# Raw-x weight blocks in the head, a bf16 copy of matrix two made DRAM to DRAM, and a longer chunk-by-chunk end

## The diff under test

1. Head: the first four blocks of matrix one (`HB = 4`) are loaded into the still empty `U3_` and multiplied with chunks 0 and 1 as they arrive, before any statistics. The eight results are corrected in PSUM by VectorE (`unfold`), with the mean, the inverse deviation and the column sums of the weights, which TensorE takes with 128 narrow matmuls. Blocks 4 and 5 then run on the normalised chunks.
2. Matrix two: every half block is read once by GpSimd's queue as f32 and written to a DRAM tensor in bf16 (`precast`), 64 transfers of 1 MB read and 0.5 MB written: two a step from step 12 of stage 0 on, one in three steps of four in stage 1. Stages 2 and 3 load from the copy. The LoRA columns lie in the second half only.
3. End: `SKEW = 20`. The last 20 blocks run on chunk 2 and then on chunk 3; the last two of them are not loaded twice (`SAME = 2`). The outputs of chunk 2 are formed in the 8 steps after its last unit. The y of chunk 3 is loaded ahead into `U2_` and `U0_`, and added and stored from there.
4. The background passes of stage 0 begin five steps later, in the first pass with 10 steps a chunk instead of 12, and the outputs of chunks 0 and 1 are spread over more steps.

```diff
-SKEW = 8
+SKEW = 20
+SAME = 2
+HB = 4
+FIRST_BG = {0: 6, 1: 1, 2: 1}
+PA = {0: 10, 1: 12, 2: 12}
...
+    for oc in range(OC - SKEW, OC):
+        steps.append((3, ls, "F", oc, (2,)))
+        ls += 1
+    for oc in list(range(OC - SAME, OC)) + list(range(OC - SKEW, OC - SAME)):
+        steps.append((3, ls, "F", oc, (3,)))
+        ls += 1
...
+def build_precast():
+    want = [(oc, kh) for oc in PRE for kh in range(2)]
+    at, n = {}, 0
+    for i, (s, ls, kind, oc, chunks) in enumerate(STEPS):
+        take = 0
+        if s == 0 and ls >= 12:
+            take = 2
+        elif s == 1 and ls % 4:
+            take = 1
...
+            def head():
                 for g in range(NG):
+                    if g % 8 == 0:
+                        t.wait_ge(hw_in[g // 8], 16)
+                        t.wait_ge(hw_in[2 + g // 8], 16)
                     if g % 2 == 0:
+                        t.wait_ge(ux_in[0][g // 2], 16)
+                    for o in range(2):
+                        raw(0, o, 2 * g)
+                        raw(0, o, 2 * g + 1)
+                    head_sums(0, g)
+                    if g == 11:
+                        weight_sums((0, 1), psM[1])
+                for o in (2, 3):
+                    for k in range(KT):
+                        if k % 16 == 0:
+                            t.wait_ge(hw_in[2 * o + k // 16], 16)
+                        raw(0, o, k)
+                t.wait_ge(st_a, 1)
+                weight_sums((2, 3), psM[0])
+                t.wait_ge(z_ev, 2)
+                t.wait_ge(ws_a, 1)
+                for b in range(9):
+                    if b < 8:
+                        t.wait_ge(ux_in[1][b], 16)
+                        for o in (0, 1):
+                            for k in range(4 * b, 4 * b + 4):
+                                raw(1, o, k)
+                    if b == 1:
+                        t.wait_ge(z_ev, 4)
+                    if b > 0:
+                        for o in (2, 3):
+                            for k in range(4 * b - 4, 4 * b):
+                                raw(1, o, k)
+                        head_sums(1, 2 * b - 2)
+                        head_sums(1, 2 * b - 1)
...
+            def unfold(c, o):
+                n = UNIT_OF[("A", c, o)]
                 v.wait_ge(mm_unit, n + 1)
+                v.wait_ge(ws_a, 1 + o // 2)
+                held(v.scalar_tensor_tensor(bank(n)[:], mb[c][:], wsn[:, o:o + 1], bank(n)[:],
                                             ALU.mult, ALU.add))
                 settle()
+                v.tensor_mul(bank(n)[:], bank(n)[:], ib[c][:]).then_inc(fix_ok, 1)
...
+            def end_y(g):
+                zt = grp(U[1], g)
+                held(v.tensor_sub(two(zt), two(zt), both(mb[1])))
+                settle()
+                held(v.tensor_mul(two(zt), two(zt), both(ib[1])))
+                settle()
+                v.wait_ge(y3_in[g], 16)
+                v.tensor_add(y3(g), y3(g), zt).then_inc(y3_ok, 1)
...
+            def precast(oc, kh):
+                if kh == 0:
+                    g.dma_start(wsF0[oc], wF0[oc]).then_inc(w_cast, 16)
+                else:
+                    g.dma_start(wsF1[oc], wF1[oc]).then_inc(w_cast, 16)
...
+            for l in range(NW, len(LOADS)):
+                i, kh = LOADS[l]
+                s, ls, kind, oc, chunks = STEPS[i]
+                if s == 2 and ls == 0 and kh == 0:
+                    g.wait_ge(w_cast, 16 * NPRECAST)
+                weights(l)
+                if kh == 1:
+                    if rest:
+                        if rest[0] == (3, 0):
+                            g.wait_ge(mm_unit, NRAW)
+                        x_load(*rest.pop(0))
+                    for oc, half in PRECAST[i]:
+                        precast(oc, half)
```

More of the change, by code:

```diff
@@ L24 @@
 HPOS = 30
-SKEW = 8
[L26 to L34, removed]
+SKEW = 20
+SAME = 2
+HB = 4
+NRAW = 2 * HB
 NW = 5
@@ L38, with stage @@
 NQ = 2
+FIRST_BG = {0: 6, 1: 1, 2: 1}
+PA = {0: 10, 1: 12, 2: 12}
+FIN_A = {s: FIRST_BG[s] + PA[s] for s in PA}
+FIN_B = {s: FIN_A[s] + PA[s] + 1 for s in PA}
+P2A = {0: list(range(17, 25)), 1: list(range(14, 22)), 2: list(range(14, 22))}
+BG = {0: (2, 3), 1: (0, 1), 2: (2, 3), 3: (0, 1)}
+PRE = list(range(OC))
 def build_steps():
     steps = []
-    def stage(s, kind, order, pair, lora_pair):
+    def stage(s, kind, pair, lora_pair):
         ls = 0
-        for oc in order:
+        for oc in range(OC):
             if lora_pair is not None and ls == HPOS:
@@ L52, in stage @@
             ls += 1
[L54 to L57, removed]
+    stage(0, "A", (0, 1), None)
+    stage(1, "A", (2, 3), (0, 1))
+    stage(2, "F", (0, 1), (2, 3))
     ls = 0
@@ L70, with build_loads @@
 NSTEP = len(STEPS)
+END2 = OC
+def build_loads():
+    loads, at, freed_by = [], {}, {}
+    for i, (s, ls, kind, oc, chunks) in enumerate(STEPS):
+        if s == 0 and oc < HB:
+            continue
+        if s == 3 and END2 <= ls < END2 + SAME:
+            for kh in range(2):
+                at[(i, kh)] = at[(i - SAME, kh)]
+                freed_by[at[(i, kh)]] = i
+            continue
+        for kh in range(2):
+            at[(i, kh)] = len(loads)
+            freed_by[len(loads)] = i
+            loads.append((i, kh))
+    return loads, at, freed_by
+LOADS, LOAD_AT, FREED_BY = build_loads()
 def build_units():
     units = [[] for _ in STEPS]
-    of, place, n = {}, {}, 0
+    of, last, place, n = {}, {}, {}, 0
     for i, (s, ls, kind, oc, chunks) in enumerate(STEPS):
@@ L80, in build_units @@
         pairs = [(c, oc) for c in chunks]
[L81 to L84, removed]
+        if i < 2:
+            pairs = [(i, o) for o in range(HB)]
+        elif i < HB:
+            pairs = []
+        elif i < HB + 2:
+            pairs = [(i - HB, HB), (i - HB, HB + 1)]
         for c, o in pairs:
@@ L88, in build_units @@
             units[i].append((n, c, o, k))
-            of[(kind, c, k)] = n
+            of[(kind, c, o)] = n
+            if k == OC - 1:
+                last[(kind, c)] = n
             n += 1
-    return units, of
-UNITS, UNIT_OF = build_units()
-POS = {(st[0], o): u[3] for st, us in zip(STEPS, UNITS) for u in us for o in (u[2],)}
+    return units, of, last
+UNITS, UNIT_OF, LAST_OF = build_units()
 UNITS_BY = [sum(len(u) for u in UNITS[:i + 1]) for i in range(NSTEP)]
 H_BY = [sum(1 for st in STEPS[:i + 1] if st[2] == "H") for i in range(NSTEP)]
-FIRST = 2 if FOLD else 0
-BG = {0: (2, 3), 1: (0, 1), 2: (2, 3), 3: (0, 1)}
+HALF_NO = {}
+for _i in range(NSTEP):
+    for _l in (LOAD_AT.get((_i, 0)),):
+        if _l is not None and FREED_BY[_l] == _i and STEPS[_i][2] != "H":
+            HALF_NO[_l] = len(HALF_NO) + 1
+def build_precast():
+    want = [(oc, kh) for oc in PRE for kh in range(2)]
+    at, n = {}, 0
+    for i, (s, ls, kind, oc, chunks) in enumerate(STEPS):
+        take = 0
[3 more added lines that the diff above has]
+            take = 1
+        at[i] = want[n:n + take]
+        n += len(at[i])
+    return at, n
+PRECAST, NPRECAST = build_precast()
+assert NPRECAST == 2 * len(PRE)
 def build_nc():
@@ L206, in grp, with head_w, y3, bank @@
             return t[:, g * G2:(g + 1) * G2]
+        def head_w(o, kh):
+            j = 2 * o + kh
+            return U[3][:, j * 2048:(j + 1) * 2048]
+        def y3(g):
+            home = U[2] if g < 8 else U[0]
+            return home[:, g % 8 * 2048:(g % 8 + 1) * 2048].bitcast(F32)
+        def bank(n):
+            if n == NRAW:
+                return psE[0]
+            if n == NRAW + 1:
+                return psM[0]
+            return P[n % 4]
         def two(t):
@@ L229, in build_nc @@
                     RING[(s, c, g)] = len(RING)
-        for c in (2, 3):
-            for g in range(NG):
-                RING[(4, c, g)] = len(RING)
+        for g in range(NG):
+            RING[(4, 2, g)] = len(RING)
         SQ = {}
@@ L242, in pass1 @@
             a, b = BG[s]
[L243 to L247, removed]
+            for c, first in ((a, FIRST_BG[s]), (b, FIN_A[s] + 1)):
+                if first <= ls < first + PA[s]:
+                    q = ls - first
+                    return [(c, g) for g in range(NG * q // PA[s], NG * (q + 1) // PA[s])]
             return []
@@ L272, in build_nc, with pass2b @@
[L272 to L277, removed]
+            if ls in P2A[s]:
+                k = P2A[s].index(ls)
+                n = len(P2A[s])
+                return [(a, g) for g in range(NG * k // n, NG * (k + 1) // n)]
+            return []
+        def pass2b(s, ls):
+            if FIN_B[s] <= ls < FIN_B[s] + 4:
+                return [(BG[s][1], 4 * (ls - FIN_B[s]) + g) for g in range(4)]
+            return []
@@ new lines, in build_outs @@
+        def build_outs():
+            todo = [(3, c, g) for c in (0, 1) for g in range(NG)]
+            at, n = {}, 0
+            for ls in range(1, END2):
+                take = 2 if ls < OC - SKEW else 1
+                at[ls] = todo[n:n + take]
```

(248 more changed lines are left out.)

351 lines of the change are left out of this document (135 added, 216 removed).

## The program it belongs to

```python
def _layernorm(x, axis=-1, eps=1e-5):
    m = jnp.mean(x, axis=axis, keepdims=True)
    v = jnp.var(x, axis=axis, keepdims=True)
    return (x - m) / jnp.sqrt(v + eps)

# x: (4, 4096, 4096) float32; weight, W_base: (4096, 4096)
attn(x) = einsum('bsi,oi->bso', x, weight) + bias

ffn(x):                                   # 8 experts, rank 16, top 2
    probs = softmax(xf @ W_router.T)
    topk_p, topk_i = top_k(probs, 2);  topk_p /= sum(topk_p)
    w = sum(one_hot(topk_i, 8) * topk_p[..., None], axis=1)
    h = einsum('td,erd->ter', xf, lora_A)
    lora_out = einsum('ter,eor,te->to', h, lora_B, w) * 2.0
    return x @ W_base.T + b_base + lora_out

x = x + _layernorm(attn(_layernorm(x)))
x = x + _layernorm(ffn(_layernorm(x)))
```

## Where the time went without the edit

| | |
|---|---|
| time, median of 3 runs (lowest to highest) | 2071.95 us (2069.93 to 2167.03) |
| the profiled execution: span of its slowest core | 2083.1 us |
| spans of the 8 cores in it | 2049.9 to 2083.1 us |
| TensorE busy | 1930.7 us, 93% of the span |
| VectorE, ScalarE, GpSimd busy | 1021.9, 555.3, 163.4 us |
| moved by the core's DMA engines | 352.63 MB, mean 169 GB/s |
| GpSimd's DMA queue (casting loads) | 166.38 MB, 51.9% of the 16 engines' span |
| SyncE's DMA queue (x, y, z, out) | 184.61 MB, 27.3% |

### One profiled run, no edit

One profiled execution on the slowest core, in us unless ns is written; L12 is line 12 of the kernel. 1 busy time (PEld: TensorE's weight loads), 2 busy tenths in 40 slices (PEclk: granted clock), 3 DMA queues, 4 the chain that ended last, 5 costly groups with the idle time before them and its releaser, 6 DMA issues.

```text
span 2083.1 us, 25455 instructions; the slowest of 8 cores (2049.9 to 2083.1 us)
## 1 busy us (share of the span) xinstructions
PE 1930.7 (93%) x8987; PEld 863.2 (41%) x9160; DVE 1021.9 (49%) x1505; ACT 555.3 (27%) x781; POOL 163.4 (8%) x313
## 2 busy tenths in 40 slices
PE   4699999999999999999999999999999999999820
PEld 1144444444444444445444444444444444444300
DVE  2543455545356567563355557664244434312376
ACT  4322232221333333331333333331121111111100
POOL 2011110000000000000000000000000000001100
PEclk8699999999999999999999999999788999999965
DMA  9578875555699989974699988984489999759988
GB/s 153 82 119 133 132 131 101 92 101 92 132 216 212 231 179 226 226 141 78 126 202 231 205 196 204 227 181 87 78 204 218 214 234 241 156 83 152 201 267 288
DMA packets 109278, 352.63 MB, mean 169 GB/s; under 512 B 12384, under 2 KB 12384, under 8 KB 109152
## 3 DMA queue, kind: packets, MB, share of 16 engines
q0 software_dynamic: 44496, 166.38, 51.9%
q1 hardware_dynamic: 64656, 184.61, 27.3%
HBM read 425.03 MB, written 92.27 MB: 248 GB/s over the span
## 4 chain that ended last, share of the span: by engine, by line
PE 87%; DMA 6%; DVE 3%; issue 1%; another core or an unknown queue 1%; ACT 1%; POOL 0%; SPq 0%; DVEq 0%; ACTq 0%; POOLq 0%
PE P_ L396 83%; DMA xr_<-yd 3%; DMA U_<-xT 2%; DMA out<-xr_ 1%; PE psE_ L396 1%; PE P_ L407 1%; DVE xr_ L586 1%; PE psM_ L432 1%; DVE U_ L615 1%; DVE U_ L613 0%; ACT sqb_ L788 0%; DVE U_ L583 0%; PE psE_ L307 0%; DVE U_ L571 0%
## 5 line engine op out<-in xcount | busy, mean ns | idle before, releaser
L396 PE MATMUL P_<-U_,w_ 128*128 128x512 bf16 x8026 | 1831.8, 386 | 40.2 <-DVE U_ L615 23.2
L396 PEld LDWEIGHTS P_<-U_,w_ 128*128 128x128 bf16 x8192 | 806.8, 99 | 1042.6 <-issue 158.2
L520 DVE TENSOR_TENSOR accS_<-accS_,zst_ 128x512 f32<-128x512 f32 x186 | 128.4, 690 | 436.8 <-ACT sqe_ L776 436.8
L775 ACT ACTIVATE zst_<-P_,bis 128x512 bf16<-128x512 f32 x192 | 131.3, 684 | 547.0 <-PE P_ L396 430.0
L776 ACT ACTIVATE sqe_<-P_,bis 128x512 bf16<-128x512 f32 x256 | 174.2, 680 | 0.0
L533 DVE TENSOR_TENSOR accQ_<-accQ_,sqe_ 128x512 f32<-128x512 f32 x248 | 169.5, 683 | 0.0
L820 ACT CAST U_<-xr_ 128x1024 bf16<-128x1024 f32 x64 | 66.9, 1046 | 325.9 <-DVE xr_ L586 325.9
L775 ACT ACTIVATE U_<-P_,bis 128x512 bf16<-128x512 f32 x64 | 44.0, 687 | 399.0 <-PE P_ L407 389.7
L872 POOL DMA_DIRECT2D w_<-wF x144 | 76.0, 528 | 894.9 <-PE P_ L396 430.4
L571 DVE TENSOR_TENSOR zr_<-zr_,mb_ 128x1024 bf16<-128x1024 bf16 x96 | 66.1, 689 | 157.6 <-DMA zr_<-zd 155.8
L869 POOL DMA_DIRECT2D w_<-wA x128 | 68.0, 534 | 880.8 <-PE P_ L396 835.5
(11 more groups left out here) (68 smaller groups left out, 421.0 us busy)
## 6 DMA issues: line engine op xcount, KB each, us to landing
w_<-wF POOLq DMA_DIRECT2D x144, 544.0 KB, 9.2
w_<-wA POOLq DMA_DIRECT2D x128, 512.0 KB, 6.5
xr_<-xT SPq DMA_DIRECT2D x64, 512.0 KB, 10.8
yd<-xr_ SPq DMA_DIRECT2D x64, 512.0 KB, 8.3
xr_<-yd SPq DMA_DIRECT2D x64, 512.0 KB, 7.8
out<-xr_ SPq DMA_DIRECT2D x64, 512.0 KB, 4.7
zd<-zst_ SPq DMA_DIRECT2D x96, 256.0 KB, 7.5
zr_<-zd SPq DMA_DIRECT2D x96, 256.0 KB, 11.5
```

Of the source, the lines that this page charges most:

```text
L396: m = t.matmul(bank[:], wt[:, q * 128:(q + 1) * 128], col(U[c], k), start=(k == 0), stop=(k == KT - 1 and kind != "F"))
L520: held(v.tensor_add(tgt, tgt, src))
L775: a.activation(z, P[n % 4][:], AF.Identity, bias=b)
```

## Measured

Change in run time: +4.9%.

The changed kernel takes 2170.31 us (median of 4 runs, 2163.01 to 2170.85) against 2070.94 us: the ratio is 1.049 with a 95% interval of 1.0464 to 1.0515. It is slower by 5%, some 100 us; 2010 was forecast. In some executions of a kernel the cores of one die ran at a lower granted clock and took longer: medians and counts here take in every execution, ratios leave those out.

The account below looks back on a forecast made before the run. Between head and tail the kernel was taken as bound by TensorE. From 2070.94 us, 35 us won in the head and 34 in the tail, less 10 of waits, made 60 won: 2010 us, range 1975 to 2060.

Parts of the forecast that it names:

- The head: Start of the kernel: twelve units done near 138 us against two at 112, 43 us won, 35 counted.
- The tail: After the last weight matmul: about 60 us left of 94, with chunk 2 written under matmuls, so 34 won.
- The last 20 blocks: Last 20 steps: y and weights ask 7 to 10 us of DMA per 6.9 us step, so some waits.
- The price of the casts: Stages 0 and 1: two casts a step, if like weight blocks, fill 12.3 + 0.8 of 13.8 us; stage 1 reaches about 1.
- The rival: Stages 0 and 1: casts cost DMA engines double, weights wait some 80 us, about 2080 us in all; no separate chance given.

## Review

### Why the prediction was wrong

The main cause of the 5%: the 64 DRAM-to-DRAM casts that make the bf16 copy of matrix two cost 5.0 us of all the core's DMA bandwidth each, and were put into stages 0 and 1 (matrix one), which had no room for them. They delayed stage 2 by 160 to 182 us, against 34 us won in the head and 35 in the tail. With the casts taken out, TensorE was busy without a gap through stages 0 and 1 and reached the router step near the end of stage 1 at 938 us instead of 1098 to 1120; with the copy alone added to the kernel before, casts and all, the ratio to that kernel was 1.067.

- **The head: right.** It was forecast that eight units (one weight block times one chunk) on raw x, and four more, end near 138 us against two units at 112; of the 43 us that this gives, 35 were counted, with no reason said. Those twelve units ended at 145 us, seven later, and without the casts the router step came 34 us earlier than before (938.6 against 973.0).
- **The tail: right.** About 60 us behind the last matmul and 34 won were forecast; 59 remain, of 94.
- **The last 20 blocks: right, given the copy.** Some waits were feared; from the router step of stage 2 to the last matmul on weights it took 498 us against 496. What the prediction never said is that this hangs on the bf16 copy: with f32 loads there the stretch took 582 to 607 us, and the kernel 2094.5 us.
- **The price of the casts: the step that failed.** The prediction let two casts in a step of stage 0 be "like weight blocks", 3.1 us each, so that a step's four transfers filled 12.3 + 0.8 of 13.8 us, and counted 10 us of waits in all. That price was worked out from GB/s that count what is written to SBUF. A cast cost 5.02 us and a weight load 3.25, so such a step asks 2 x 5.02 + 2 x 3.25 + 0.8 = 17.3 us; measured were 17.8. In early stage 1 the DMA share was 0.83 before, without any cast, and the 24 casts of stage 1 came on top.
- **The rival.** The prediction named one that comes near: casts at double price, weights that wait through stages 0 and 1 for 80 us, 2080 us in all. The price was 1.5 times, yet the loss twice as large. On core 5 between 145 and 1100 us TensorE stood idle for 137 us, and its matmuls took 45 us more, at a mean granted clock of 0.92; together the 182. The 80 us held neither the full sum of 64 casts (321 us of DMA time, of which, as the delay shows, idle DMA time absorbed only about half) nor the clock. It also had the path wrong for stage 1: of the 137 us only 48 were waits for weights, nearly all in stage 0. In stage 1 the loads of z on SyncE's queue came late (VectorE waited 184 us for them, against 18 before), ScalarE and VectorE fell behind with them, and TensorE waited 89 us for those two.

That it was capacity and not queue order, three things show. All casts ahead of everything took 318 us by themselves. The same casts spread evenly, at one a step, still left the kernel at a ratio of 1.03, the idle time having moved from stage 0 to stage 1. And in stage 1 of that kernel TensorE waited 137 us without once waiting for weights; the late loads behind it were on another queue than the casts. In stage 0 weight loads did stand behind casts, but because the engines were full.

The bytes agree. The copy adds 34.6 MB of DRAM writes and saves hardly any reads (422 MB against 425): one f32 reading by the casts and the bf16 readings of stages 2 and 3, with 18 blocks twice, stand for the two f32 readings of before, with 8 blocks twice. And it put 64 x 1.62 = 104 MB of reads and writes into stages 0 and 1, which could not hide them. Stored out of SBUF from blocks that stage 2 had loaded anyway, the copy saved 34.6 MB of reads against the casts, and the kernel with the same head and end took 2049.3 us, a ratio of 0.988 to the kernel before.

### What to carry to other kernels

Price a transfer by all the DRAM bytes that it reads and writes, at the rate that the trace shows when the DMA share stands at 1, and add it to the stage in which it runs: a DRAM-to-DRAM pass pays on both sides. Here the middle of stage 0, with a DMA share of 0.55 before, had room for one cast a step but not for two, and early stage 1, at 0.83, had no room for one. When DMA engines are full, look at every queue: here the transfers that hurt most in stage 1 were not on the queue of the casts. When parts of a change look independent, ask which needs which: here the new head and the longer chunk-by-chunk end together were a loss of 1.1% without the bf16 copy.

### What the runs showed of the hardware

- Four kinds of transfer on GpSimd's queue (casts of f32 to bf16 from DRAM into DRAM and into SBUF, and copies of bf16 and of f32 from DRAM to DRAM) all ran at 323 to 330 GB/s a core when reads and writes of DRAM were added, with 8 cores at once. The profile's GB/s, which count the written side, were 109 to 111 for the casts into DRAM and 168 to 171 for those into SBUF.
- Waiting cost TensorE twice here. In 300 to 400 us of the changed kernel 359 matmuls were run, and 465 in the same window without the casts, where it never waits: 106 x 0.216 = 23 us lost, of which 14.5 idle and 8 in matmuls that ran slower, part of them at the lower of the two clocks, 1.2 instead of 2.4 GHz (mean granted clock 0.91).
